# One-hot selection of the condition weights, a merged first load and a different warm-up, in an eight-core attention and FFN kernel

### What does this kernel compute?

```python
# x (64, 32, 512); cond and lora: one index per batch item
t = einsum('bct,bcd->bdt', x, cond_weights[cond])        # cond_weights (16, 32, 32): mixes the 32 tokens
q, k, v = split(silu(t @ qkv_w.T))                       # 32 heads of 128, interleaved per head
kv-decayed attention over blocks of 32                   # one block here: scores * diag_decay, no carry
attn = norm_w * rms_norm(out); x = x + (sigmoid(t @ gate_w.T) * attn) @ out_w.T
h = silu(gate(x)) * up(x); y = down(h)                   # F = 1376, each with a rank-16 LoRA picked by lora
x = x + y @ (alpha * sign(W)).T + bias
```

### Which lines change?

The host puts constants, the whole table of condition weights (512 rows as four columns of blocks of 128 rows) and the indices into one tensor of 128 rows, `head`, which is the first load. The second load holds x and the first weight unit in rows of 8 KB. VectorE compares the indices with row numbers and builds a one-hot matrix for each tile; four matmuls of it with the table give, in PSUM, every output row's chosen weights repeated for four blocks; one multiply with a block mask makes `mixw`. The indirect DMAs of the condition weights are gone, and so is the wait of the SyncE queue for them. The split of unit 0 is done in halves, its low half after those of `t_lo`, and the first values have an order of their own. The load of `xt` moves behind load 18. Fourteen warm-up matmuls become seven, with the eight selecting matmuls behind them. The gather of `b_rows` and the side tasks after it move one step or two later.

```diff
-WARM = 14
+WARM = 7
-    SIDE_AT[[("Q", 4), ("Q", 5), ("G", 2), ("Q", 6), ("G", 3)][n]] = task
+    SIDE_AT[[("Q", 5), ("Q", 6), ("G", 2), ("Q", 7), ("G", 3)][n]] = task
...
-            sp.dma_start(idx_sb[:, :], idx_in).then_inc(ld_idx, 16)
-            sp.dma_start(raw[:, 0, 0:UNIT], weights[0, :, 0:UNIT]).then_inc(ld_first, 16)
-            sp.dma_start(xk[:, :, :], x_tok).then_inc(ld_x, 16)
-            sp.wait_ge(ld_gath[0], 16)
+            sp.dma_start(head[:, :], head_in).then_inc(ld_head, 16)
+            sp.dma_start(x_and_first, x_w).then_inc(ld_first, 16)
             sp.dma_start(raw[:, 0, UNIT:2 * UNIT], weights[0, :, UNIT:2 * UNIT]).then_inc(ld_raw[0], 16)
             load_weights(1)
             load_weights(2)
...
-            sp.dma_start(xt[:, :, :], x_t).then_inc(ld_xt, 16)
             for n in range(4, LOADS):
...
+                if n == 18:
+                    sp.dma_start(xt[:, :, :], x_t).then_inc(ld_xt, 16)
...
-            pool.wait_ge(idx_done, 1)
-            for t in range(TILES):
-                pool.indirect_dma_start(gath[:, t, :], None, cond_w,
-                                        bass.IndirectOffsetOnAxis(ap=cond_at[:, t:t + 1], axis=0)
-                                        ).then_inc(ld_gath[t], 16)
-            pool.wait_ge(idx_done, 3)
-            pool.wait_ge(formed, 3)
+            pool.wait_ge(idx_done, 2)
+            pool.wait_ge(formed, PROJ["Q", 2] + 1)
...
+            def select():
+                for t in range(TILES):
+                    pe.wait_ge(onehot_done, t + 1)
+                    for k in range(KH):
+                        mm = pe.matmul(bank_sel[t][:, 0:P], onehot[:, t, k, :],
+                                       table[:, k, :].unsqueeze(1).to_broadcast([P, BPT, SEQ]),
+                                       start=k == 0, stop=k == KH - 1)
+                    mm.then_inc(sel_done, 1)
...
+            def first_values():
+                dst = [open_projection(("V", 0, t)) for t in range(TILES)]
+                for k in range(2):
+                    pe.wait_ge(first_hi, k + 1)
+                    for t in range(TILES):
+                        pe.wait_ge(t_hi_done, t + 1)
+                        pe.matmul(dst[t][:, :], t_hi[:, k, col(t)], w_hi[:, 0, col(k, BANK)], start=k == 0, stop=False)
+                for t in range(TILES):
+                    pe.wait_ge(t_lo_done, t + 1)
+                    for k in range(2):
+                        pe.matmul(dst[t][:, :], t_lo[:, k, col(t)], w_hi[:, 0, col(k, BANK)], start=False, stop=False)
+                for k in range(2):
+                    pe.wait_ge(first_lo, k + 1)
+                    for t in range(TILES):
+                        pe.matmul(dst[t][:, :], t_hi[:, k, col(t)], w_lo[:, 0, col(k, BANK)], start=False, stop=False)
+                pe.wait_ge(lo_done, 1)
+                for t in range(TILES):
+                    for k in range(2, KH):
+                        at = col(k - 2, BANK)
+                        mm = three(pe, dst[t][:, :], t_hi[:, k, col(t)], t_lo[:, k, col(t)], w_hi[:, 1, at],
+                                   w_lo[:, 1, at], False, k == KH - 1)
+                    mm.then_inc(proj_done, 1)
...
             for _ in range(WARM):
-                pe.matmul(bank_s[:, 0:P], ones[:, :], ones[:, :], start=True, stop=True)
+                pe.matmul(bank_p[0][:, 0:P], ones[:, :], ones[:, :], start=True, stop=True)
+            select()
             mix()
...
-            unit_hi(0)
+            act.wait_ge(ld_first, 16)
             for t in range(TILES):
+                act.activation(w_hi[:, 0, col(t, HID)], raw[:, 0, col(t, HID)], ACT.Copy).then_inc(first_hi, 1)
                 act.wait_ge(mix_done, t + 1)
...
-                for b in range(BPT):
-                    rows = col(b, SEQ)
-                    dve.tensor_copy(mixw[rows, t, rows], gath[rows, t, :]).then_inc(mixw_done, 1)
-            unit_lo(0)
+                dve.tensor_tensor(onehot[:, t, :, :].rearrange("p k (b c) -> p k b c", c=SEQ),
+                                  own_cond[:, :, col(t, BPT)].unsqueeze(3).to_broadcast(shape),
+                                  const[:, EYE:EYE + SEQ].unsqueeze(1).unsqueeze(1).to_broadcast(shape), ALU.mult
+                                  ).then_inc(onehot_done, 1)
+            for t in range(TILES):
+                dve.wait_ge(sel_done, t + 1)
+                dve.tensor_tensor(mixw[:, t, :].rearrange("p (b n) -> p b n", n=SEQ),
+                                  bank_sel[t][:, 0:P].rearrange("p (b n) -> p b n", n=SEQ),
+                                  const[:, BLK:BLK + BPT].unsqueeze(2).to_broadcast(shape), ALU.mult
+                                  ).then_inc(mixw_done, 1)
...
+            for k in range(2):
+                at = col(k, HID)
+                dve.wait_ge(first_hi, k + 1)
+                dve.tensor_tensor(w_lo[:, 0, at], raw[:, 0, at], w_hi[:, 0, at].bitcast(F32), ALU.subtract
+                                  ).then_inc(first_lo, 1)
...
+            x_w=np.concatenate([x_tok, weights[0, :, 0:UNIT]], 1),
```

More of the change, by code:

```diff
@@ L43 @@
 RING, RAWS, AHEAD = 6, 4, 4
-WARM = 14
+WARM = 7
+CK, BLK, EYE = 2 + B, 6 + B, 10 + B
+TAB = EYE + SEQ
+IDX = TAB + KH * SEQ
+HEAD = IDX + 2 * B + 1
 BROW = 2 * FP + HID
@@ L143, in col, with build @@
     return slice(n * w, (n + 1) * w)
-def build(nc, idx_in, consts, x_tok, x_t, cond_w, weights, ffn_w, masks, norm, b_rows, a_rows, lin_n, lin_t,
+def build(nc, head_in, x_w, x_t, weights, ffn_w, masks, norm, b_rows, a_rows, lin_n, lin_t,
           bias, out):
@@ L168, in piece_at @@
             return banks_of_two[n // 2][:, col(n % 2, TOK)]
-        raw = sb("raw", [P, RAWS, 2 * UNIT])
+        side_raw = sb("side_raw", [P, BROW + RAWS * 2 * UNIT])
+        side = side_raw[:, 0:BROW]
+        raw = side_raw[:, BROW:].rearrange("p (n c) -> p n c", n=RAWS)
+        x_and_first = side_raw[:, BROW - TILES * HID:BROW + UNIT]
         w_hi = sb("w_hi", [P, RING, UNIT], F32R)
@@ L177, in build @@
         alpha = sb("alpha", [P, KH])
-        idx_sb = sb("idx_sb", [P, TILES + 1 + B], I32)
-        const = sb("const", [P, 3 + B])
-        cond_at = sb("cond_at", [P, TILES], U32)
+        head = sb("head", [P, HEAD])
+        const, idx = head[:, 0:TAB], head[:, IDX:HEAD].bitcast(I32)
+        table = head[:, TAB:IDX].rearrange("p (k n) -> p k n", k=KH)
+        own_cond = sb("own_cond", [P, KH, B])
         b_at = sb("b_at", [P, 1], U32)
@@ L188, in build @@
         xt = sb("xt", [P, KH, TOK])
-        side = sb("side", [P, BROW])
         b_hi, b_lo = sb("b_hi", [P, 2 * FP], F32R), sb("b_lo", [P, 2 * FP], F32R)
@@ L216, in build @@
         sgn = sb("sgn", [P, KH, HID], F32R)
-        ld_idx, ld_const, ld_x, ld_xt = sem("ld_idx"), sem("ld_const"), sem("ld_x"), sem("ld_xt")
+        ld_head, ld_first, ld_xt = sem("ld_head"), sem("ld_first"), sem("ld_xt")
         ld_norm, ld_bias = sem("ld_norm"), sem("ld_bias")
-        ld_gath = [sem(f"ld_gath{t}") for t in range(TILES)]
-        ld_first = sem("ld_first")
         ld_raw = [sem(f"ld_raw{n}") for n in range(RAWS)]
@@ L226, in build @@
         stored = sem("stored")
-        idx_done, mixw_zero, mixw_done = sem("idx_done"), sem("mixw_zero"), sem("mixw_done")
+        idx_done, own_done, onehot_done, sel_done, mixw_done = (
+            sem("idx_done"), sem("own_done"), sem("onehot_done"), sem("sel_done"), sem("mixw_done"))
+        first_hi, first_lo = sem("first_hi"), sem("first_lo")
         ones_set, warm_set = sem("ones_set"), sem("warm_set")
@@ L255, in build @@
         side_a = side[:, 0:B * AROW].rearrange("p (b n) -> p b n", b=B)
[L256 to L259, removed]
+        xk = side[:, BROW - TILES * HID:BROW].rearrange("p (t n) -> p t n", t=TILES)
+        at = 0
+        onehot = side[:, at:at + TILES * KH * P].rearrange("p (t k n) -> p t k n", t=TILES, k=KH)
+        at += TILES * KH * P
+        mixw = side[:, at:at + TILES * P].rearrange("p (t n) -> p t n", t=TILES)
+        bank_sel = [bank_s, bank_o[0]]
         side_lin = side[:, 0:KH * HID].rearrange("p (k n) -> p k n", k=KH)
@@ L289, in own_batch @@
         def own_batch(m):
-            return const[:, 3:3 + B].unsqueeze(1).unsqueeze(3).to_broadcast([P, m, B, SEQ])
+            return const[:, 2:2 + B].unsqueeze(1).unsqueeze(3).to_broadcast([P, m, B, SEQ])
         def three(pe, dst, l_h, l_l, r_h, r_l, first, last, shared=False):
@@ L304, in load_weights @@
                 if n >= RAWS:
-                    sp.wait_ge(lo_done, LOAD_END[n - RAWS])
+                    sp.wait_ge(lo_done, LOAD_END[n - RAWS] - 1)
                 if n < ATT_LOADS:
@@ L376, in _ @@
         def _(pe):
+            def select():
[6 more added lines that the diff above has]
+                    mm.then_inc(sel_done, 1)
             def mix():
-                pe.wait_ge(ld_x, 16)
+                pe.wait_ge(ld_first, 16)
                 for t in range(TILES):
-                    pe.wait_ge(mixw_done, BPT * (t + 1))
```

(79 more changed lines are left out.)

### Where does the old version spend its time?

The page is one execution under the profiler, slowest core; times in us unless marked ns, Lnnn a source line. Parts: engine busy times, 40 slices in busy tenths (PEclk is TensorE's granted clock), DMA queues, the critical chain, the costliest instruction groups (busy, mean ns, idle before and its releaser), DMA issues.

```text
span 338.2 us, 7922 instructions; the slowest of 8 cores (336.5 to 338.2 us)
## 1 busy us (share of the span) xinstructions
PE 327.1 (97%) x2981; PEld 315.1 (93%) x2981; DVE 183.3 (54%) x253; ACT 182.0 (54%) x279; POOL 33.6 (10%) x34
## 2 busy tenths in 40 slices
PE   6689999999999999999999999999999999999996
PEld 6669999999998999899999989998999999999996
DVE  1444377686373755645464735455455846654434
ACT  1356368927554963765287437527565256664321
POOL 2001001018403000300110030003002000000000
PEclk9599999999999999999999999999999999999999
DMA  5699997484973464574716747752522004552001
GB/s 79 173 328 327 299 331 265 141 286 152 321 268 133 159 228 169 201 279 156 246 32 249 243 134 267 239 176 101 186 95 95 1 8 181 194 182 93 3 0 64
DMA packets 10997, 59.89 MB, mean 177 GB/s; under 512 B 1840, under 2 KB 2384, under 8 KB 5584
## 3 DMA queue, kind: packets, MB, share of 16 engines
q1 hardware_dynamic: 9648, 54.03, 48.0%
q0 software_dynamic: 880, 5.08, 4.6%
q10 hardware_dynamic: 432, 0.27, 0.3%
HBM read 58.85 MB, written 0.52 MB: 176 GB/s over the span
## 4 chain that ended last, share of the span: by engine, by line
PE 89%; DMA 5%; DVE 2%; ACT 1%; issue 1%; SPq 0%; DVEq 0%; ACTq 0%
PE bank L295 24%; PE bank L296 23%; PE bank L297 23%; PE bank L450 4%; PE bank L409 4%; PE bank L410 4%; PE bank L414 4%; DMA raw<-weights_dram 3%; PE bank L437 2%; DMA side<-cond_w_dram,cond_at 2%; DMA const<-consts_dram 1%; ACT w_hi L645 1%; PE bank L571 1%; DVE res L908 1%; DVE w_lo L773 0%
## 5 line engine op out<-in xcount | busy, mean ns | idle before, releaser
L773 DVE TENSOR_TENSOR w_lo<-raw,w_hi 128x1024 fp32r<-128x1024 f32 (+1 forms) x86 | 97.3, 1154 | 49.9 <-ACT w_hi L645 48.2
L295 PE MATMUL bank<-t_hi,w_hi 128*128 128x256 f32 x384 | 108.1, 281 | 0.3 <-DVE w_lo L773 0.3
L296 PE MATMUL bank<-t_lo,w_hi 128*128 128x256 f32 x384 | 107.9, 281 | 0.0
L297 PE MATMUL bank<-t_hi,w_lo 128*128 128x256 f32 x384 | 107.8, 281 | 0.0
L645 ACT ACTIVATE w_hi<-raw 128x1024 fp32r<-128x1024 f32 (+1 forms) x86 | 83.2, 994 | 18.8 <-DMA raw<-weights_dram 17.7
L295 PEld LDWEIGHTS bank<-t_hi,w_hi 128*128 128x128 f32 x384 | 72.3, 188 | 1.0 <-issue 0.7
L296 PEld LDWEIGHTS bank<-t_lo,w_hi 128*128 128x128 f32 x384 | 72.4, 188 | 0.3
L297 PEld LDWEIGHTS bank<-t_hi,w_lo 128*128 128x128 f32 x384 | 72.4, 188 | 0.0
L295 PE MATMUL bank<-go_hi,w_hi 128*128 128x256 f32 x128 | 36.8, 288 | 0.5 <-DVE go_lo L804 0.2
L296 PE MATMUL bank<-go_lo,w_hi 128*128 128x256 f32 x128 | 36.0, 281 | 0.0
L297 PE MATMUL bank<-go_hi,w_lo 128*128 128x256 f32 x128 | 36.0, 281 | 0.0
(11 more groups left out here) (129 smaller groups left out, 498.9 us busy)
## 6 DMA issues: line engine op xcount, KB each, us to landing
raw<-weights_dram SPq DMA_DIRECT2D x39, 1024.0 KB, 6.2
raw<-ffn_w_dram SPq DMA_DIRECT2D x11, 768.0 KB, 4.3
mask_sb<-masks_dram SPq DMA_DIRECT2D x8, 256.0 KB, 7.2
raw<-weights_dram SPq DMA_DIRECT2D x2, 512.0 KB, 6.7
side<-lin_n_dram POOLq DMA_DIRECT2D x1, 1024.0 KB, 5.7
side<-lin_t_dram POOLq DMA_DIRECT2D x1, 1024.0 KB, 5.6
side<-x_tok_dram SPq DMA_DIRECT2D x1, 512.0 KB, 8.2
xt<-x_t_dram SPq DMA_DIRECT2D x1, 512.0 KB
```

What stands on the lines that cost most here:

```text
L295: pe.matmul(dst, l_h, r_h, start=first, stop=False, skip_group_check=shared)
L296: pe.matmul(dst, l_h, r_l, start=False, stop=False, skip_group_check=shared)
L297: return pe.matmul(dst, l_l, r_h, start=False, stop=last, skip_group_check=shared)
L773: dve.tensor_tensor(lo, src, hi.bitcast(F32), ALU.subtract).then_inc(lo_done, 1)
```

### How fast was the old version?

| what | value |
|---|---|
| time, median of 3 runs | 340.54 us (339.99 to 340.57) |
| the profiled execution's own time | 339.75 us |
| its span, slowest core | 338.2 us (all cores 336.5 to 338.2) |
| PE, PEld busy | 327.1 us (97%), 315.1 us (93%) |
| DVE, ACT, POOL busy | 183.3 us (54%), 182.0 us (54%), 33.6 us (10%) |
| chain that ended last | PE 89%, DMA 5%, DVE 2%, ACT 1%, issue 1% |
| PE in window 22.5 to 40 us | 17.44 of 17.50 us busy, granted clock 1.00, DMA share 0.98 |
| PE in window 8 to 11.4 us | 0 us busy, granted clock 0.63 |
| PE in window 11.4 to 14.8 us | 3.38 of 3.40 us busy, granted clock 0.50 |
| PE in window 100 to 338 us | 234.62 of 238.00 us busy, granted clock 1.00, DMA share 0.43 |

### What did the forecast say?

TensorE, hardly idle after the query projection starts, was taken as the bound; that start moves from 22.56 to 19.9 us, 2.7 us, set by load 1. With moving xt's load, 3.2 us off 340.5 gives 337.3 us, range 335.4 to 339.2 us.

### Faster or slower?

New time over old: 0.9892, so faster.

The changed kernel takes 336.79 us (median of 4 runs, 335.54 to 337.36) against 340.55 us before (339.99 to 340.57). The ratio is 0.9892, 95% interval 0.987 to 0.9914. The profiled execution took 337.36 us, with a span of 335.8 us on its slowest core, core 1; it is the slowest of the four. A few executions, of whichever kernel, show the cores of one die at a lower granted clock and take longer (at worst 377.6 us, with clocks of 0.81 to 0.83); the ratios leave them out, the medians do not.

What follows compares the result with a forecast made beforehand.

Steps and rivals of the forecast that it cites:

- The start of the query projection sets the end: From 22.56 us on TensorE hardly ever idles, so the time moves by as much as the first query projection's start.
- The merged megabyte at 9.5 to 10 us: Load of x and first weight unit lands then, so the mix starts 1.4 to 1.9 us earlier than 11.41 us.
- The feared delay to 15 us: Loads issued at once delay the merged load, mix at half clock, 341.6 us; chance of slower 0.06.
- The mix at full clock in about 2 us: Selecting matmuls fill TensorE's gap ahead of the mix, which takes about 2 us instead of 3.75 us.
- Load 1 as the bound that decides: Load 1 lands at 17.3 us, split by 19.9 us, holding the query projection beyond TensorE's 18.5 us; gain 2.7 us.
- First values in about 6 us and a short wait: First values start near 12 us, need about 6 us plus unit 1's split wait; query projection possible at 18.5 us.
- The sum: Earlier query projection, 2.7 us, and a little more from moving the load of xt: 3.2 us off in all.
- The 0.5 us that were added for moving the load of `xt`: Moving that load away helps a little more than the 2.7 us, making 3.2 us in all.

Runs made afterwards that it cites:

- the fillers: The changed kernel with six more 128x128 matmuls on ones between the selecting matmuls and the mix: 336.36 us, ratio 0.9887.

### Why was the prediction right in its size, and which of its steps failed?

**The main cause.** The kernel is 3.8 us faster (336.79 against 340.55 us, ratio 0.9892) because TensorE starts the first query projection earlier: at 17.5 to 20.6 us on the eight cores of the profiled execution instead of 21.3 to 22.6 us. That takes both halves of the change, the selection by matmul and the early loads. The loads issued early in the kernel before, with the indirect fetch kept, gave nothing (ratio 1.0009, 0.9994 to 1.0023): the fetch took 7.0 to 8.2 us on the eight cores instead of 5.7 to 6.3 us, and the mix started at 12.5 to 13.7 us instead of 11.2 to 11.8 us. The changed kernel with its loads held back until the merged load had landed kept only 0.35% (338.76 us, ratio 0.9965, 0.9935 to 0.9996), as the second weight unit came late. Selection by matmul makes the mix independent of a small late transfer; only then can the loads be issued at once without delaying it.

The two profiled executions are only 2.4 us apart (337.36 against 339.75 us), and their latest starts 2.0 us (20.56 against 22.57 us). The profiled one of the changed kernel is its slowest, and three of its cores lost time to the clock, as told below.

**The start of the query projection sets the end.** Right. Its distance to the end of the span lies between 315.2 and 316.0 us in both kernels, on cores whose starts lie 5 us apart.

**The merged megabyte at 9.5 to 10 us.** Slightly too late, harmless: mixes start at 8.3 to 9.8 us. The load waits little for its competitors; with them held back, the mix started at 8.1 to 9.0 us. The feared delay to 15 us did not come.

**The mix at full clock in about 2 us.** Right on five cores (2.02 us), wrong on three, where TensorE had idled 1.9 to 2.4 us ahead of the mix and the granted clock fell to half between 9.8 and 10.3 us; there the mix took 3.2 to 3.65 us. Idle time alone does not sort them: core 0 idled 2.5 us and kept its clock. What sets the three apart in this trace is two things together: their selecting matmuls had still run partly at half clock (2.8 to 3.1 us, against 2.03 us on core 0 for the same 16), and then they idled 1.9 us or more. Those three have the longest spans, 335.3 to 335.8 against 332.7 to 334.1 us, and the metric is that of the slowest. Of the four executions of the changed kernel, the two with cores at a mean clock of 0.994 to 0.995 took 337.36 and 337.25 us, the two without 336.33 and 335.54 us. With the old fourteen warm-up matmuls in the changed kernel, or with six more ahead of the mix, no core fell (336.02 and 336.36 us); the four executions with fourteen lie within 0.19 us, but a gain in time over the changed kernel is not shown. The Trainium skill, "TensorE: Matmul & The Clock Gate", Part 1, says that the default state is throttled and that activity releases it. By that, the trace agrees: the first warm-up matmuls take 0.24 us each (14 in 3.3 us), those of a mix at full clock 0.126 us.

**Load 1 as the bound that decides.** Load 1 brings the weights of the query projection. The prediction had it land at 17.3 us, ready at 19.9 us with its splits, and said "That bound decides over 18.5". This step failed. Five cores started the query projection at 17.5 to 18.8 us. On core 7 ScalarE begins load 1's split at 13.45 us, having waited 1.3 us for it:

```profile
13.45 2.01 ACT L671 ACTIVATE w_hi<-side_raw 128x1024 fp32r<-128x1024 f32 x2 [1.27 <-DMA side_raw<-weights_dram]
```

So load 1 had landed about 4 us before the estimate (by 13.1 to 14.1 us on the five cores whose ScalarE waited for it), and TensorE never waited for it. On core 1 the splits of units 1, 2 and 3 ran back to back. The estimate was 3.3 MB at 240 GB/s from 3.5 us on. Core 7 moved 297 GB/s from 3.5 to 13.4 us, 2.9 MB in all: the rate was too low, and the bytes somewhat too many.

**First values in about 6 us and a short wait.** Too short: the products of the first two weight units took 7.3 us, with two waits of 0.5 to 0.6 us each. The cause is in the diff and was not costed. On ScalarE the second half of the first unit's split stands ahead of the second tile's `t_hi`, which TensorE waits for. On VectorE the low half of the first unit stands behind the splits of the mixed tokens, so unit 1's low half comes late. With the old order put back they took 5.7 us, and the way from the mix to the query projection 8.1 instead of 9.2 us; in the time no difference is shown (335.66 us, ratio 0.9899, 0.9871 to 0.9926).

**The sum.** 3.2 us was forecast and 3.8 us measured. That it came close is partly luck: the bound of 19.9 us that was not there stands near the 20.0 to 20.6 us at which the three slowed cores start, for another reason, the half clock and the longer first values. The 0.5 us that were added for moving the load of `xt` come from no row, and that move was not tried alone.

### What carries over to other kernels?

Ahead of the first real work of TensorE, follow the chain of small transfers, not the bytes. Here a fetch of two times 16 KB held the start up, while 3.5 MB of weights in flight behind the merged load moved the mix by less than 1 us (8.3 to 9.8 us against 8.1 to 9.0 us). A queue's wait that holds back big loads may be protecting a small one; take away the small one first, and only then the wait. When the order of work is changed to start an engine sooner, count to the end of the stage, not to its first instruction: here the start won 0.5 us and the stage lost 1.6 us. When warm-up work is cut, look at every core: the time is that of the one whose clock falls.

### What did the runs show of the hardware?

A small indirect fetch pays for large loads on another queue: two fetches of 16 KB were waited for 5.7 to 6.3 us with 1 MB of loads issued ahead of them, and 7.0 to 8.2 us with 3.5 MB of weights more. The Trainium skill, "DMA: Bandwidth & Descriptors", section "Queues, rings and completion order", says that each DMA engine takes turns between the queue rows that have work, a packet at a time. The longer fetch agrees with that, though no run here shows the turns themselves.

The granted clock reads 1.00 from the start of the trace, also where matmuls run at half speed: with the fillers, core 5 shows 1.00 up to 17 us, while its selecting matmuls take 0.234 us each until 9 us and those of its mix 0.122 us. In the first microseconds the duration of one matmul is the better clock.
